# Normalising a group's attention output with one reciprocal and one multiply instead of four pairs

### Which function is being tuned?

```python
scores = jnp.einsum('bkgsd,bktd->bkgst', qg4, k) / jnp.sqrt(D)
attn = jax.nn.softmax(scores, axis=-1)
out = jnp.einsum('bkgst,bktd->bkgsd', attn, v)
...
out = out * jax.nn.silu(gate)
return out @ Wo
```

### Which lines change?

In all groups but the last, part 1 of `take_out` on VectorE inverts all 512 columns of denominators in one operation and multiplies them in with one more, and signals `att_made` four times over at once. Parts 2 to 4 do nothing there. Part 0, ScalarE's copy, all waits, and the last group stay as they were.

```diff
                         vec.tensor_tensor(to, to, ps[:, OB], ALU.mult).then_inc(s["pv_taken"], 1)
                         return
+                    if n + 1 < GCS * BATCH:
+                        if part == 1:
+                            to = gT[:, g, chunk(c)]
+                            vec.wait_ge(s["pv_taken"], n + 1)
+                            vec.wait_ge(s["den_taken"], n + 1)
+                            then(vec.reciprocal(rden[:], rden[:]))
+                            vec.tensor_tensor(to, to, rden[:], ALU.mult).then_inc(s["att_made"], TPC)
+                        return
                     cols = slice((part - 1) * P, part * P)
```

### What does the profiler show before the change?

How to read it: one execution, slowest core, us unless ns; L and a number is a source line. 1 busy time by engine, 2 the same in 40 slices (tenths; PEclk the granted TensorE clock), 3 DMA queues, 4 the chain that set the end, 5 groups by cost and what they waited for, 6 DMA issues and landing times.

```text
span 1189.6 us, 18210 instructions
## 1 busy us (share of the span) xinstructions
PE 1057.6 (89%) x6106; PEld 606.9 (51%) x6106; DVE 810.0 (68%) x2081; ACT 648.4 (55%) x1380; POOL 268.2 (23%) x266
## 2 busy tenths in 40 slices
PE   2989956999889889998989889998999988999997
PEld 1555543766344346664555346664554433565475
DVE  4587865667778777775867786775657877564563
ACT  1447524444478545445877445445885544656543
POOL 2343315000500041315000650415004105001310
PEclk8899966899999899999999899999999999999999
DMA  4124202654100031554332142555231002344121
GB/s 123 40 68 127 74 18 69 201 163 140 48 1 2 18 109 61 164 163 137 101 83 59 46 133 74 172 151 151 85 103 45 17 9 81 111 132 134 45 77 31
DMA packets 96211, 106.05 MB, mean 89 GB/s; under 512 B 12400, under 2 KB 74744, under 8 KB 96120
## 3 DMA queue, kind: packets, MB, share of 16 engines
q1 hardware_dynamic: 89464, 92.18, 26.3%
q0 software_dynamic: 6144, 12.60, 3.4%
q10 hardware_dynamic: 512, 0.13, 0.1%
HBM read 84.29 MB, written 26.22 MB: 93 GB/s over the span
## 4 chain that ended last, share of the span: by engine, by line
PE 54%; DVE 15%; issue 10%; ACT 10%; POOL 8%; DMA 2%; SPq 0%; ACTq 0%; DVEq 0%; POOLq 0%
PE ps L719 7%; PE ps L776 7%; PE ps L664 6%; PE ps L805 6%; PE ps L816 5%; PE ps L792 5%; POOL y L1463 5%; PE ps L730 4%; PE ps L674 4%; DVE mpart L1353 4%; POOL xs_rows L1445 2%; ACT xt L884 2%; DVE rden L1382 2%; ACT qT L1001 2%; PE ps L739 2%
## 5 line engine op out<-in xcount | busy, mean ns | idle before, releaser
L1353 DVE TENSOR_REDUCE mpart<-ps 128x1 f32<-128x512 f32 x512 | 346.8, 687 | 147.1 <-PE ps L776 144.3
L1010 ACT ACTIVATE prob<-ps 128x512 f32<-128x512 f32 x512 | 286.6, 597 | 198.3 <-PE ps L792 195.9
L776 PE MATMUL ps<-kT,qT 96*128 96x512 f32 x512 | 244.1, 481 | 15.9 <-DVE mpart L1353 15.4
L792 PE MATMUL ps<-qT,kT 97*128 97x512 f32 x512 | 192.7, 432 | 3.4 <-ACT prob L1010 3.3
L776 PEld LDWEIGHTS ps<-kT,qT 96*128 96x128 f32 x512 | 100.7, 197 | 161.8 <-DVE mpart L1353 114.6
L1463 POOL DMA_INDIRECT y<-ys_rows,slot x96 | 91.6, 954 | 297.2 <-DMA ys_rows<-ys 162.2
L805 PE MATMUL ps<-prob,val 128*32 128x512 f32 x1024 | 142.2, 629 | 0.0
L816 PE MATMUL ps<-prob,twos 128*32 128x512 f32 x1024 | 139.7, 618 | 0.0
L1445 POOL DMA_INDIRECT xs_rows<-xt,slot x96 | 93.5, 974 | 183.6 <-DVE slot L1267 132.9
L719 PEld LDWEIGHTS ps<-xsT,w 128*128 128x128 f32 x828 | 110.0, 198 | 30.9 <-issue 25.5
L719 PE MATMUL ps<-xsT,w 128*128 128x128 f32 x828 | 116.2, 286 | 2.0 <-DVE g_r L1080 0.7
(11 more groups left out here) (186 smaller groups left out, 1333.6 us busy)
## 6 DMA issues: line engine op xcount, KB each, us to landing
w<-packed SPq DMA_DIRECT2D x69, 384.0 KB, 3.7
w<-packed SPq DMA_DIRECT2D x69, 321.0 KB, 3.2
xs<-xs_rows SPq DMA_DIRECT2D x30, 256.0 KB, 4.6
ys_rows<-ys SPq DMA_DIRECT2D x30, 256.0 KB, 4.4
x_seq<-in_xT SPq DMA_DIRECT2D x4, 512.0 KB, 4.1
w<-in_up SPq DMA_DIRECT2D x16, 128.0 KB, 2.3
w<-in_gate_up SPq DMA_DIRECT2D x16, 128.0 KB, 2.4
w<-in_down SPq DMA_DIRECT2D x16, 128.0 KB, 2.7
```

Of the source, the lines that this page charges most:

```text
L776: pe.matmul(ps[:, to], qT[0:3 * HD, (b * GCS + m // MU) % NQS, j, t % TPC * P:(t % TPC + 1) * P], kT[0:3 * HD, b % 2, g, chunk(c)], start= ...
L792: pe.matmul(ps[:, to], kT[:, b % 2, group_and_chunk(gc)[0], t * P:(t + 1) * P], qT[:, (b * GCS + gc) % NQS, j], start=True, stop=True).the ...
L1010: act.activation(prob[n % NP][:, j], ps[:, bank["score", n * G + j]], ACT.Exp, scale=SCALE)\
L1353: vec.tensor_reduce(mpart[:, g, j, t, c:c + 1], ps[:, bank["max", b, m]], AX.X, ALU.max)\
```

### What were the times without the change?

| what | value |
|---|---|
| time, median of 3 runs (lowest to highest) | 1192.89 us (1191.21 to 1194.53) |
| profiled execution, its own time | 1191.63 us |
| its span | 1189.6 us |
| mean granted TensorE clock | 0.95 |
| TensorE matmul busy | 1057.6 us, 89% |
| VectorE busy | 810.0 us, 68% |
| ScalarE busy | 648.4 us, 55% |
| GpSimd busy | 268.2 us, 23% |

### What was predicted before the run?

TensorE was taken to set the pace, its maxima's matmuls at most two banks ahead of VectorE's reductions. Stops of 16 us less 6 us of saved work gave 10 us net: 1203 us, range 1187 to 1220 us.

### Did it help?

The edit cost 1.7% of the run time.

The changed kernel takes 1211.15 us (median of 3 runs, 1207.61 to 1219.33) against 1192.89 us (1191.21 to 1194.53): 18.3 us more, a ratio of 1.0166 with a 95% interval of 1.0112 to 1.0221. Slower, although VectorE issues 90 operations fewer.

The account below looks back on a forecast made before the run.

Parts of the forecast that it names:

- the side: The whole kernel: slower by over 0.3%, chance 0.62, against 0.20 for faster and 0.18 for within 0.3%.
- what the merging saves: VectorE's denominators: reciprocal 3.3 us against 3.8 for four, multiply 0.68 against 1.17; about 1.0 us a group, 15 over 15.
- 6 us of the saving: VectorE's saved work on the path that sets the end: some 6 us of 15 us would count.
- the reciprocals' 2% of the chain: Chain of the kernel before: reciprocals hold 2%, about 24 of their 60 us, the basis for the saving that counts.
- the stall: TensorE at the maxima's two banks: after 2.13 us of work it stops for up to 1.9 us a group.
- 1.1 us over all 15 groups: TensorE's stop behind the unbroken VectorE block: taken as 1.1 us a group, 16 us over 15 groups.
- 16 us of stalls: TensorE's stops at full banks, summed over 15 groups: 16 us lost, before the 6 us saved.
- the credit for less VectorE work: Shorter reciprocals and multiplies on VectorE: 6 us taken off the 16 us of stops.

### Why was the prediction right about the side and short in size?

**Main cause.** An unbroken stretch of 4.04 us on VectorE holds up whatever TensorE needs from VectorE next, in a kernel where TensorE sets the pace and VectorE is busy two thirds of the time. Four pieces of 1.24 us with other work between them do not. In these runs the time follows the length of the stretch. Against the kernel before, with its four small pairs apart, two halves of 2.2 us took 0.7% longer (1204.21 us against 1195.33 in the same comparison), the merged pair 1.7% (1211.15 against 1192.89), and the same four small pairs in one 4.83 us row 2.5% (1227.34 against 1195.33). The last shows that the loss comes without any merged operation, and the merged pair put 0.62 steps later (1217.77 us against 1193.84, 1.7% again by the runs' ratio) that it is not bound to one place.

**Right: what the merging saves.** The prediction put the merged reciprocal at 3.3 us and the multiply at 0.68 us, about 1.0 us a group. They measured 3.34 and 0.69 us, 0.9 us a group by the sum of the records. From first start to last end a merged pair took 4.14 us and the four small pairs in a row 4.83, 0.7 us apart. The Trainium skill, VectorE: DVE Perf Modes, in the section on the TRN2 errata, says that a single large tile pays the fixed latency once where many small ones pay it each, and the rows agree: 3.34 us against 4 x 0.944.

**Wrong: that 6 us of the saving would count.** The prediction took the reciprocals' 2% of the chain as time that shorter work gives back. Their share rose to 3% instead, since the merged pair sits on the chain as one piece. What was gained has another origin, which the prediction missed: the output projection's wait for the normalised output, 6.8 us before, is gone, because all of it is now ready earlier. That comes from the place and not from the merging: with the four small pairs in one row, where no work was saved, this wait is gone too. That 6.8 is near the 6 us predicted is luck.

**Right in direction, too narrow in mechanism: the stall.** The prediction said that TensorE fills two banks with maxima, works for 2.13 us and then stops for up to 1.9 us. This is what the trace shows, but the waits are 2.3 to 2.4 us: it left out that a reduction of 0.69 us must follow the stretch before a bank is free. It also spread 1.1 us over all 15 groups; in the trace six groups have such a wait, five of 2.31 to 2.38 us and one of 1.88, 13.6 us together. Over the run the wait for reductions grew by 14.4 us, from 15.4 to 29.8, near the 16 us predicted. The banks are only one place where the delay shows. With the maxima moved away from the stretch in both forms, the merged pair still cost 18.7 us more than the four parts (1212.17 against 1193.46 us), while the wait for reductions differed by 1.6 us: TensorE waited for the norm, the recurrence and the experts instead. In the timeline of one norm, its statistics stood behind the merged pair for 2.2 us.

**Missing: matmuls that run slower after a wait.** In the profiled executions TensorE's idle time grew by 13.6 us and its matmul time by 6.3 us, together the 19.6 us between the spans to within 0.3 us; the prediction had only the first. After a 2.38 us standstill a maximum's matmul took 0.80 us instead of 0.50 and two gate matmuls 1.73 instead of 1.02. The granted clock was 1.00 up to the end of that standstill and 0.54 in the 3.7 us behind it, near the lower of its two levels (1.2 and 2.4 GHz), as the windows view of the kernel after shows (us; busy of TensorE, weight loads, VectorE, ScalarE, GpSimd; clock, DMA share, GB/s):

```profile
958.93:967.50 8.57, 6.27 (x38) 3.09 (x34) 7.29 (x10) 3.38 (x7) 0.00 (x0) 1.00 0.00 0
967.50:971.20 3.70, 3.62 (x10) 1.93 (x14) 3.37 (x11) 1.08 (x2) 0.00 (x0) 0.54 0.02 4
```

The stretch ahead of it, between two groups' ends, holds a standstill of 2.31 us too; its mean granted clock was 0.89 and its matmuls were busy 41.3 us, against 0.96 and 38.8 before. These are its rows, of the kernel before and then of the kernel after:

```profile
900.04:942.45 42.41, 38.82 (x221) 16.15 (x213) 32.65 (x74) 21.71 (x42) 17.29 (x18) 0.96 0.13 37
```

```profile
912.55:958.93 46.38, 41.29 (x221) 17.20 (x213) 32.44 (x68) 21.71 (x42) 17.20 (x18) 0.89 0.12 34
```

The stretch grew by 4.0 us, of which 2.5 are the same 221 matmul rows taking longer. The Trainium skill, TensorE: Matmul & The Clock Gate, Part 1, holds that TensorE's clock is throttled by default and released by activity. By that rule, the trace agrees: slow rows follow each of the five waits of 2.31 to 2.38 us, at once in three groups and about 1 us later in the other two, and with those waits filled with useless matmuls (1206.66 us in the median of six runs) the granted clock there was 1.00 in the trace, which is of the fastest run. How many microseconds of the 18.3 are the clock's is open: the mean granted clock of the kernel before alone varied between 0.930 and 0.951 from run to run, and the fill moved the median by 4.5 us with overlapping intervals. Runs at one clock give a rough estimate: at 0.945 the changed kernel took 1207.61 us, and seven runs of the kernel before at 0.944 or 0.945, from the later comparisons, 1191.50 to 1197.53 us. So about 10 to 16 us remain at an equal clock, which fits the 13.6 us of added idle time.

**The sum.** Predicted were 16 us of stalls less 6 us of saved work, 1203 us. Found in one traced execution of each kernel are 20.4 us of added waits (14.4 for reductions, 6.0 for the rest), 6.8 us less at the output projection, and 6.3 us of slower matmuls. Two terms were too small: the stalls, 16 us against 20.4, and the slower matmuls, which the sum put at nothing. A third had the wrong cause: the credit for less VectorE work did not show, and a shorter wait elsewhere happened to be as large. The forecast side and range held; the size, 10 us, was a little over half of the 18.3 measured.

### What carries over to other kernels?

On an engine that serves the bottleneck and has time to spare, the longest stretch without a break can count for more than the number of operations: look for the work that stands behind it and how far the bottleneck can run ahead. Fusing small operations there can cost more than their overhead, and a four-way split with other work between the pieces may be what keeps the bottleneck going. The Trainium skill, Perfetto Trace Analysis, Optimizing Scalar/DVE Operations, says both halves of this: larger operations can help "if the engine is saturated", and where Vector is not saturated but causes bubbles elsewhere, "breaking up instructions may allow work to be completed sooner". Here VectorE was 68% busy, and the split form is the faster by 18.3 us.

### What did the runs show of the hardware that was not expected?

TensorE's granted clock fell behind standstills of 2.31 to 2.38 us: it was 0.50 to 0.71 in the 4 us after each of the five long waits of the kernel after, and 1.00 at the same places in the trace with the waits filled.

A reciprocal's time is nearly linear in its columns with a small fixed part: 203 ns for 8 columns, 944 for 128, 1.74 us for 256 and 3.34 us for 512. Four times 128 columns cost 13% more than 512 at once, so even the ideal gain of merging was small beside what 4 us without a break cost.

Moving a wait is easy to mistake for removing it: with the maxima out of the stretch's way, the merged pair added 1.6 us to TensorE's wait for reductions instead of 14.4, and its total cost stayed at 18.7 us against 18.3.
